# The order of the first loads on one queue: weights between the pieces of x

**Trace summary.** One profiled execution on the slowest core, in us unless ns is written; L12 is line 12 of the kernel. 1 busy time (PEld: TensorE's weight loads), 2 busy tenths in 40 slices (PEclk: granted clock), 3 DMA queues, 4 the chain that ended last, 5 costly groups with the idle time before them and its releaser, 6 DMA issues.

```text
span 788.8 us, 13108 instructions
## 1 busy us (share of the span) xinstructions
PE 725.0 (92%) x4069; PEld 528.6 (67%) x4070; DVE 510.3 (65%) x1220; ACT 233.6 (30%) x469; POOL 82.6 (10%) x103
## 2 busy tenths in 40 slices
PE   3989998899999999698899999999999899999698
PEld 2545555685867888455577777677776578877565
DVE  5678887858030846568667787487784666277543
ACT  4511112611313311430022223322325566111440
POOL 8000000000000000617201000130001211000000
PEclk9999999999999999799999999999999899999999
DMA  9920000000030000654547634462223413000002
GB/s 308 405 110 1 1 1 2 1 0 1 1 130 1 1 0 1 208 210 187 208 154 254 207 107 145 124 208 83 80 85 98 147 38 107 1 0 0 27 27 78
DMA packets 39965, 73.82 MB, mean 94 GB/s; under 512 B 3600, under 2 KB 13652, under 8 KB 39659
## 3 DMA queue, kind: packets, MB, share of 16 engines
q1 hardware_dynamic: 35010, 57.18, 21.3%
q0 software_dynamic: 4496, 15.49, 5.8%
q10 hardware_dynamic: 408, 0.50, 0.2%
HBM read 47.65 MB, written 25.51 MB: 93 GB/s over the span
## 4 chain that ended last, share of the span: by engine, by line
PE 36%; DVE 5%; ACT 3%; issue 3%; DMA 2%; DVEq 1%; ACTq 0%
PE PS L1991 7%; PE PS L316 7%; PE PS L2006 6%; PE PS L1676 2%; PE PS L1685 2%; PE PS L2096 2%; PE PS L1980 2%; PE PS L1659 1%; PE PS L2104 1%; PE PS L1637 1%; PE PS L1628 1%; DMA back<-expert_out,slot 1%; PE PS L1999 1%; DMA xg<-routed 1%; PE PS L2109 1%
## 5 line engine op out<-in xcount | busy, mean ns | idle before, releaser
L316 PEld LDWEIGHTS PS<-hot_key_a,hot_w_a 128*128 128x128 bf16 x972 | 72.7, 98 | 29.8 <-issue 20.8
L316 PE MATMUL PS<-hot_key_a,hot_w_a 128*128 128x160 bf16 x972 | 87.6, 233 | 4.9 <-DVE A L273 2.1
L203 DVE TENSOR_TENSOR hot_w_a<-hot_src_a,part 128x768 bf16<-128x768 bf16 x162 | 85.6, 553 | 8.1 <-DVE hot_key_a L196 5.7
L417 PE MATMUL PS<-XT,w_gate 128*128 128x256 f32 x320 | 86.3, 393 | 0.0
L435 PE MATMUL PS<-w_gnn,XT 128*128 128x512 f32 x160 | 78.3, 615 | 2.1 <-DMA w_gnn<-in_gnn_w 2.1
L1991 PE MATMUL PS<-W,xgT 128*128 x272 | 67.4, 392 | 2.0 <-ACT xgT L2253 2.0
L2006 PE MATMUL PS<-W,hT 128*128 x136 | 65.3, 602 | 0.1
L417 PEld LDWEIGHTS PS<-XT,w_gate 128*128 128x128 f32 x320 | 55.6, 193 | 5.6 <-issue 1.4
L316 PEld LDWEIGHTS PS<-hot_key_c,hot_src_c 128*128 128x128 bf16 x324 | 26.1, 99 | 46.1 <-issue 20.7
L1991 PEld LDWEIGHTS PS<-W,xgT 128*128 128x128 f32 x272 | 49.9, 193 | 8.3 <-issue 2.7
L316 PE MATMUL PS<-hot_key_c,hot_src_c 128*128 128x160 bf16 x324 | 41.1, 236 | 8.5 <-DVE hot_key_c L196 7.6
(11 more groups left out here) (284 smaller groups left out, 1267.0 us busy)
## 6 DMA issues: line engine op xcount, KB each, us to landing
routed<-zeros SPq DMA_DIRECT2D x2, 4352.0 KB, 26.5
xg<-routed SPq DMA_DIRECT2D x34, 256.0 KB, 2.8
expert_out<-yo SPq DMA_DIRECT2D x34, 256.0 KB, 2.1
W<-in_W_sp SPq DMA_DIRECT2D x16, 512.0 KB, 8.5
X<-in_x SPq DMA_DIRECT2D x8, 512.0 KB, 6.3
W<-in_W_fq POOLq DMA_DIRECT2D x8, 512.0 KB, 5.1
W<-in_W_fq SPq DMA_DIRECT2D x8, 512.0 KB, 4.5
w_gnn<-in_gnn_w SPq DMA_DIRECT2D x2, 1024.0 KB, 14.7
```

Of the source, the lines that this page charges most:

```text
L203: return dve.tensor_tensor(to.rearrange("p r (m t) -> p r m t", t=2), hot.rearrange("p r (m t) -> p r m t", t=2), pairs(part[:, m, :, :, : ...
L316: mm = pe.matmul(self.bank(i, p)[:, 0:KW], rows[:, r, :], self.hot_key[:, p, r, :], start=(j == 0 and (s == 0 or not self.weighted)), stop ...
L417: m = pe.matmul(PS[4 + g % 2][:, 0:CH], w_gate[l][:, k, g * P:(g + 1) * P], XT[:, k, ds(c * CH, CH)], start=(k == 0), stop=(k == KD - 1))
```

**Old kernel.**

| | before |
|---|---|
| time, median of 3 | 792.24 us (790.42 to 793.28) |
| the profiled execution's own time | 790.7 us |
| its span | 788.8 us |
| TensorE matmul busy | 725.0 us (92%) |
| VectorE busy | 510.3 us (65%) |
| ScalarE busy | 233.6 us (30%) |
| bytes moved, first two of 40 slices (19.7 us each) | 308 and 405 GB/s |
| w_gnn loads, 1024 KB, median from issue to landing | 14.7 us |
| X loads, 512 KB, median from issue to landing | 6.3 us |

**Task.**

```python
def _mpconv(x, src, dst, norm, W, b, Wr, br):
    h_in = x
    h = x @ W.T                                   # product weight
    msg = norm[:, None] * h[src]
    out = jax.ops.segment_sum(msg, dst, num_segments=N) + b
    g = jax.nn.sigmoid(h_in @ Wr.T + br)          # gate weight
    return (1.0 - g) * h_in + g * out
...
h = relu(_mpconv(layernorm(x), src, dst, norm, W1, b1, Wr1, br1))
h = relu(_mpconv(h, src, dst, norm, W2, b2, Wr2, br2))
x = x + h
```

**Patch.** The load of the biases and of the first layer's product weight move up to behind piece 0 of x, and the first layer's gate weight to behind piece 2. The second layer's two weights stay behind x. The bytes and the number of loads are the same, and no other engine's program is changed.

```diff
                     for c in range(NC - 1):
                         sp.dma_start(X[:, TPC * c:TPC * (c + 1), :], tiles(TPC * c, TPC)).then_inc(x_in[c], 16)
+                        if c == 0:
+                            sp.dma_start(bcol[:, :], a["bias_cols"]).then_inc(consts_in, 16)
+                            weights_of(0)
+                        if c == 2:
+                            gate_weights_of(0)
                     sp.dma_start(X[:, NT - 2:NT - 1, :], tiles(NT - 2, 1)).then_inc(x_in[NC - 1], 16)
                     sp.wait_ge(x_pad, 1)
                     sp.dma_start(X[0:LAST, NT - 1, :], a["x"][(NT - 1) * P:N, :]).then_inc(x_in[NC - 1], 16)
-                    sp.dma_start(bcol[:, :], a["bias_cols"]).then_inc(consts_in, 16)
-                    for l in range(2):
-                        sp.dma_start(w_gnn[l][:, :, :], a[f"gnn_w{l + 1}"].rearrange("(k p) g -> p k g", p=P)).then_inc(gnn_in[l], 16)
-                        sp.dma_start(w_gate[l][:, :, :], a[f"gate_w{l + 1}"].rearrange("(k p) g -> p k g", p=P)).then_inc(gate_in[l], 16)
+                    weights_of(1)
+                    gate_weights_of(1)
```

More of the change, by code:

```diff
@@ L861, in tiles, with weights_of, gate_weights_of @@
                         return a["x"][t * P:(t + n) * P, :].rearrange("(t p) d -> p t d", p=P)
+                    def weights_of(l):
+                        sp.dma_start(w_gnn[l][:, :, :], a[f"gnn_w{l + 1}"].rearrange("(k p) g -> p k g", p=P)).then_inc(gnn_in[l], 16)
+                    def gate_weights_of(l):
+                        sp.dma_start(w_gate[l][:, :, :], a[f"gate_w{l + 1}"].rearrange("(k p) g -> p k g", p=P)).then_inc(gate_in[l], 16)
                     for c in range(NC - 1):
                         sp.dma_start(X[:, TPC * c:TPC * (c + 1), :], tiles(TPC * c, TPC)).then_inc(x_in[c], 16)
+                        if c == 0:
[3 more added lines that the diff above has]
+                            gate_weights_of(0)
                     sp.dma_start(X[:, NT - 2:NT - 1, :], tiles(NT - 2, 1)).then_inc(x_in[NC - 1], 16)
```

**Effect.** Slower: a run takes 0.56% more time than it did.

The kernel became slower. The median with the change is 797.44 us (13 runs), that of the kernel before 791.49 us (13 runs); the ratio is 1.0056 with a 95% interval of 1.0040 to 1.0072. Of 791.49 us that is 4.4 us (3.2 to 5.7); the two medians as they stand are 5.95 us apart, so the size is known only roughly. The profiled execution of the change took 793.89 us, near the fastest of its 13 (793.80), so its trace shows a mild case.

The account below looks back on a forecast made before the run. The prediction took the kernel's front to be bound by the bytes of its first loads, and later x to cost more than the 2.10 us weight wait: 792.2 + 4 gives 796.0 us, range 793.5 to 798.0.

Parts of the forecast that it names:

- the wait of 2.10 us for the product weight: Before the first projection, TensorE idles 2.10 us until the product weight lands at 17.20 us; the change can remove this.
- a longer wait for x: At the first projection, TensorE waits for x instead of the weight and starts at about 19.5 us instead of 17.20.
- the queue delivers in the order of issue: In the load queue, the weight takes the places of pieces 1 and 2; piece 1 lands at 13.07 us, not 5.72.
- The strongest way to the other side: Loads served side by side, piece 1 hardly later, about 1 us kept, 791 us; no chance of its own given.
- The edge list at 22 to 23 us: On VectorE, the edge list begins after all statistics and roots, at 22 to 23 us instead of 17.51.
- The second projection at 28.7: On TensorE, the second projection starts near 28.7 us instead of 24.64.
- The first row of the edge loop at 33: The first row of the edge loop comes near 33 us instead of 29.10.
- the landing of the last pieces: Piece 3 of x lands near 18.6 us and the last near 20, 5 us later, which delays the edge list.
- about 1 us to spare: Where the path meets VectorE's edge list, TensorE had about 1 us to spare before the change.
- nothing behind makes up for it: From the edge loop on, TensorE is over nine tenths busy, so the delay is not made up.
- The sum, 4 us: Over the whole kernel, the delay adds 4 us to 792.2 us, giving 796.
- the late root of piece 0: On VectorE, piece 0's root stands behind piece 1's statistics, so its reciprocal moves from 7.62 to about 14.8 us.

**Why the prediction was right.**

The main cause: the first layer's product weight, issued behind piece 0 of x, puts 1024 KB ahead of piece 1 and all later pieces of x. Piece 1 was in use at 11.26 us, and at 13.50 to 14.36 us in four other kernels with that load placement, instead of 5.72. From there the statistics, roots and normalisations of the pieces run one behind the other, VectorE's edge list starts at 22.33 us instead of 17.51, and the edge loop, which needs that list, at 32.52 instead of 29.10; the trace ends 3.2 us later. With the gate weight put back behind x and only the product weight early, the kernel took 797.72 us, a ratio of 1.0058 to the kernel before, as with the whole change (1.0056). With the product weight behind piece 2 and the gate weight behind x it took 794.49 us, a ratio of 1.0028: about half of the loss goes with the weight's place ahead of pieces 1 and 2.

The forecast was 796.0 us (793.5 to 798.0), and 797.44 us was measured. The mechanism, late pieces of x that delay the edge list by more than the wait for the weight costs, is shown. How near the steps on the way came is in part luck. Point by point:

- That the wait of 2.10 us for the product weight would go, and a longer wait for x come: right. The wait is gone, and the first projection starts at 20.19 us instead of 17.20 (19.5 forecast). Two errors cancel in that: piece 1 was in use 1.8 us earlier than forecast (11.26 for 13.07), and an instruction that the forecast did not have was held for 2.05 us (last point).
- That the queue delivers in the order of issue, so that piece 1 comes at 13.07 us: right in kind. The trace has 11.26, the four others with the weight behind piece 0 have 13.50 to 14.36. The strongest way to the other side, loads served side by side and piece 1 hardly later, did not happen. The Trainium skill, "DMA: Bandwidth & Descriptors", section "Queues, rings and completion order", states that each DMA engine takes the descriptors of a ring in order; the later arrivals of x (11.26 to 14.36 us instead of 5.72) agree with that.
- The edge list at 22 to 23 us: 22.33. The second projection at 28.7: 28.07. The first row of the edge loop at 33: 32.52. But the forecast put the edge list's delay down to the landing of the last pieces (piece 3 near 18.6 us, the last near 20), and in this trace VectorE waited for no piece behind piece 1: the statistics of piece 3 began at 17.11 us and those of the last piece at 19.72, each as soon as VectorE came to them. The list was late by the chain from piece 1 on, with the held instruction in it; that the same number came out is luck. With memsets in place of GpSimd's selects VectorE did wait for piece 3, until 19.19 us. That there was "about 1 us to spare" where TensorE meets the edge list: 1.4 us, and it was the list that had it (4.8 us of delay on VectorE became 3.4 us on TensorE).
- That nothing behind makes up for it: right in this trace, 3.4 us at the first row and 3.2 us at the end. With the product weight behind piece 2 it was not quite so: 3.9 us at the first row (32.98 for 29.10) and 2.9 us at the end.
- The sum, 4 us: measured 4.4 us (3.2 to 5.7). The trace that was kept, with piece 1 at 11.26 us, has 3.2 us and lies at the fast end of the runs; with piece 1 at 13.82 us (only the product weight early, memsets in place of the selects) the trace ended 4.6 us later than before.
- That the late root of piece 0, behind the statistics of piece 1, is on the path was argued, and is only half true. With each root put right behind its own statistics (and memsets in place of GpSimd's selects) the first projection came 2 us earlier after piece 1, and the kernel took 797.80 us, no less than with memsets alone (797.68 us). The edge list, which starts behind the last piece's statistics, holds the loop: it began at 23.45 us in the one and at 23.46 in the other. TensorE's clock fell to half in the first of the two, so the times alone would not settle it.
- Not in the prediction: in the new order VectorE's shift of piece 1 falls among GpSimd's selects on the count table and takes 2.21 us instead of 0.16. With the selects replaced by memsets, the shift that fell among them took 0.16 us. Counted from the arrival of piece 1 the edge loop then began 1.1 us earlier; the timed ratio with memsets, 1.0063, shows no gain. In the kernel before, the memsets alone were worth nothing (a ratio of 0.9991, 0.9966 to 1.0016).

What stays open: why piece 1 landed anywhere between 11.26 and 14.36 us with the same bytes ahead of it. That spread is larger than what the gate weight's place and the held instruction are worth together.

**What to carry to other kernels.**

The consumer that shows the wait is not always the one to serve first: what is moved forward in a queue can delay all that it passes, so follow each delayed load to what it feeds before moving another in front. Here the weight was wanted only after two pieces of x had gone through VectorE, ScalarE and TensorE, and the edge list stood behind the statistics of all pieces; VectorE's 5 us were worth more than TensorE's 2 us. Where two engines arrive at a meeting point nearly together, speeding up one of them alone brings nothing, and can leave it waiting.

**What the runs showed of the hardware that was not expected.**

- A VectorE instruction of 128x2 elements that reads two tiles (the shift of piece 1) took 2.21 us beside ten GpSimd selects that read and write the on-chip memory SBUF (14.69 to 17.18 us), and ended with the last of them at 17.18; with the gate weight back behind x the same instruction for piece 0 began at 15.95, took 1.24 us and ended at 17.19. Statistics, which read one tile, were not held: with the product weight behind piece 2 a pair of them took its usual 1.29 us from 15.27 on, among the selects. Beside memsets such a shift took 0.16 us. The Trainium skill, "SBUF — State Buffer", section "Who interferes with whom", states that a VectorE instruction with two SBUF inputs contends with a GpSimd instruction that reads SBUF, and not with one that only writes; the traces agree. They show besides that it waited through several selects, each of 0.29 us, and not through one. It is not so in every case: in the kernel before, a shift that began at 14.65 us, just ahead of the first select (14.69), took 0.34 us, with nine selects still to come.
- With the product weight behind piece 2, TensorE, kept waiting for the edge list after its first projection (busy for 1.25 of 4.50 us), had a granted clock of 0.50, the 1.2 GHz level, when work came back; the second projection took 5.90 us and, with each root right behind its own statistics, 5.53 us, against 3.62 us with the whole change, where the granted clock was 1.00, the 2.4 GHz level. The granted clock does not tell all: it reads 1.00 for the first projection too, which took 5.66 us (5.62 before), and why is not shown. Some of the loss seems to come back later (the cause was not tested): in these two kernels the edge products ran from 35.6 to 135.9 and from 39.0 to 138.7 us (100.3 and 99.7 us) and none took over 243 ns, against 101.3 us with the whole change, where the longest took 341 ns.
- With the product weight behind piece 0 the DMA engines moved only 112 to 197 GB/s between 4 and 6 us in four of five traces (298 in that of the whole change), against 353 and 342 GB/s in the two traces of the old order. The four are those in which piece 1 came at 13.50 us or later. What stopped them was not found.
